# Second attention: masked scores negated on VectorE, and one exponential per head with the row minimum as its bias

## The diff under test

The mask's matmuls leave TensorE. VectorE reads each bank as soon as it is done and writes minus the score minus the mask to SBUF, then takes one minimum per head over all 16 heads and multiplies it with the row's factor. ScalarE applies 16 exponentials in place, one for each head, with the row's factor (now negative) as scale and the head's product as bias. The buffer that holds first the scores and then the probabilities exists twice, so the loops run two tiles per turn with fixed buffer numbers. On VectorE the layer norm of t+2 moves ahead of the output's normalisation.

```diff
-                    nc.vector.tensor_scalar(factor[:], any_c[:], 1.0, None, ALU.add)
+                    nc.vector.tensor_scalar(factor[:], any_c[:], 1.0, -1.0, ALU.add, ALU.mult)
...
-                sc = place(tmp, "c_sc", [P, HK])
-                ex = place(tmp, "c_ex", [P, HK])
+                sx = place(tmp, "c_sx", [P, 2, HK])
...
+                def steps(eng, step):
+
+                    for t in range(-1, 2):
+                        step(t, t % 2)
+                    with eng.Fori(1, T // 2 - 1) as k:
+                        for u in range(2):
+                            step(2 * k + u, u)
+                    for t in range(T - 2, T + 2):
+                        step(t, t % 2)
...
                         def scores(t):
                             pe.wait_ge(q_low, t + 1)
                             if later(t):
-                                pe.wait_ge(sub_done, t)
+                                pe.wait_ge(masked, NG * t)
...
-                                mm = nc.tensor.matmul(by_head(bank_cols(ps_s, h0, h1)), identb[:],
-                                                      bias_c[:, t, :].unsqueeze(1).to_broadcast([P, h1 - h0, NK]),
-                                                      start=False, stop=True, skip_group_check=True)
-                                if g >= 1:
-                                    mm.then_inc(scores_done, 1)
+                                mm.then_inc(scores_done, 1)
...
-                                                             ex[:, c * P:c * P + KROWS[c]], ident[:])
+                                                             sx[:, u, c * P:c * P + KROWS[c]], ident[:])
...
-                        def exps(t):
-                            act.wait_ge(sub_done, t + 1)
-                            if later(t):
-                                act.wait_ge(pT_done, 3 * t)
-                            nc.scalar.activation(ex[:], sc[:], ACT.Exp, scale=factor[:, bass.ds(t, 1)]).then_inc(exp_done, 1)
+                        def exps(t, u):
+                            act.wait_ge(min_done, t + 1)
+                            for h in range(H):
+                                x = sx[:, u, h * NK:(h + 1) * NK]
+                                op = nc.scalar.activation(x, x, ACT.Exp, bias=shut[:, h:h + 1], scale=factor[:, bass.ds(t, 1)])
+                            op.then_inc(exp_done, 1)
...
-                        def maxima(t):
-                            dve.wait_ge(scores_done, 2 * t + 1)
-                            nc.vector.tensor_reduce(mx[:, 0:12], ps_s[:, 0:2 * BANK].rearrange("p (g w) -> p g w", g=2)[:, :, 0:6 * NK]
-                                                    .rearrange("p g (h k) -> p g h k", k=NK), AX.X, ALU.max)
-                            dve.wait_ge(scores_done, 2 * t + 2)
-                            nc.vector.tensor_reduce(mx[:, 12:16], by_head(bank_cols(ps_s, 12, 16)), AX.X, ALU.max
-                                                    ).then_inc(max_done, 1)
-
-                        def subtract(t):
-                            dve.wait_ge(max_done, t + 1)
+                        def masked_scores(t, u):
+
+                            for g, (h0, h1) in enumerate(HEADS):
+                                dve.wait_ge(scores_done, NG * t + g + 1)
+                                if g == 0 and (not isinstance(t, int) or t >= 2):
+                                    dve.wait_ge(pT_done, 3 * (t - 1))
+                                nc.vector.scalar_tensor_tensor(out=by_head(sx[:, u, h0 * NK:h1 * NK]), in0=by_head(bank_cols(ps_s, h0, h1)),
+                                                               scalar=-1.0, in1=bias_c[:, t, :].unsqueeze(1).to_broadcast([P, h1 - h0, NK]),
+                                                               op0=ALU.mult, op1=ALU.subtract).then_inc(masked, 1)
+
+                        def minima(t, u):
+
+                            dve.wait_ge(masked, NG * (t + 1))
+                            nc.vector.tensor_reduce(mn[:], by_head(sx[:, u, :]), AX.X, ALU.min).then_inc(mn_out, 1)
+
+                        def shifted(t):
+
+                            dve.wait_ge(mn_out, t + 1)
                             if later(t):
                                 dve.wait_ge(exp_done, t)
-                            for n, (h0, h1) in enumerate(HEADS):
-                                op = nc.vector.tensor_tensor(by_head(sc[:, h0 * NK:h1 * NK]), by_head(bank_cols(ps_s, h0, h1)),
-                                                             mx[:, h0:h1].unsqueeze(2).to_broadcast([P, h1 - h0, NK]), ALU.subtract)
-                            op.then_inc(sub_done, 1)
+                            nc.vector.tensor_scalar(shut[:], mn[:], factor[:, bass.ds(t, 1)], -1.0, ALU.mult, ALU.mult
+                                                    ).then_inc(min_done, 1)
...
-                        def step(t):
+                        def step(t, u):
                             if valid(t):
-                                maxima(t)
+                                masked_scores(t, u)
                             if valid(t - 2):
                                 low_out(t - 2)
                             if valid(t):
-                                subtract(t)
+                                minima(t, u)
+                                shifted(t)
                             if valid(t + 1):
                                 low_q(t + 1)
+                            if valid(t + 2):
+                                front(t + 2)
...
                             if valid(t - 1):
                                 norm(t - 1)
-                            if valid(t + 2):
-                                front(t + 2)
```

More of the change, by code:

```diff
@@ L1336, in attention_c @@
                 q = place(tmp, "c_q", [P, DC, P])
-                mx, rs = place(tmp, "c_mx", [P, H]), place(tmp, "c_rs", [P, H])
+                mn, shut, rs = (place(tmp, "c_" + n, [P, H]) for n in ("mn", "shut", "rs"))
                 on = place(tmp, "c_on", [P, D])
@@ L1347, in attention_c @@
                 q_high = sem("c_q_high")
-                scores_done, max_done, sub_done, exp_done = (
-                    sem("c_" + n) for n in ("scores_done", "max_done", "sub_done", "exp_done"))
+                scores_done, masked, mn_out, min_done, exp_done = (
+                    sem("c_" + n) for n in ("scores_done", "masked", "mn_out", "min_done", "exp_done"))
+                NG = len(HEADS)
                 pT_done, pT_out, o_done, recip_done, on_done = (
@@ L1400, in scores, with probs @@
                                     if a < z:
-                                        split_product(nc, bank_cols(ps_s, a, z), [q[:, m, :] for q in qT],
-                                                      [k[:, m, b, (a - m * HC) * NK:(z - m * HC) * NK] for k in KB],
-                                                      first, False, skip_group_check=True)
+                                        mm = split_product(nc, bank_cols(ps_s, a, z), [q[:, m, :] for q in qT],
+                                                           [k[:, m, b, (a - m * HC) * NK:(z - m * HC) * NK] for k in KB],
+                                                           first, z == h1, skip_group_check=True)
                                         first = False
-                                mm = nc.tensor.matmul(by_head(bank_cols(ps_s, h0, h1)), identb[:],
-                                                      bias_c[:, t, :].unsqueeze(1).to_broadcast([P, h1 - h0, NK]),
-                                                      start=False, stop=True, skip_group_check=True)
-                                if g >= 1:
-                                    mm.then_inc(scores_done, 1)
-                        def probs(t, first, last):
+                                mm.then_inc(scores_done, 1)
+                        def probs(t, u, first, last):
                             pe.wait_ge(exp_done, t + 1)
@@ L1459, in step @@
                             if valid(t - 1):
-                                probs(t - 1, 0, 2)
+                                probs(t - 1, 1 - u, 0, 2)
                             if valid(t + 1):
@@ L1463, in step @@
                             if valid(t - 1):
-                                probs(t - 1, 2, 3)
+                                probs(t - 1, 1 - u, 2, 3)
                                 values(t - 1)
@@ L1467, in step @@
                                 out_product(t - 2)
-                        pipeline(pe, step, -1, 2, T - 2, T + 2)
+                        steps(pe, step)
                     @block.scalar
@@ L1488, in queries @@
                             if later(t):
-                                act.wait_ge(scores_done, 2 * t)
+                                act.wait_ge(scores_done, NG * t)
                             nc.scalar.activation(qT[0][:], q[:], ACT.Copy).then_inc(q_high, 1)
@@ L1533, in step @@
                             if valid(t):
```

(14 more changed lines are left out.)

## The computation

```python
def _L1_xattn_ref(Q, K, V, mask, Wq, bq, Wk, bk, Wv, bv, Wo, bo):
    q = _split_heads(Q @ Wq.T + bq)
    k = _split_heads(K @ Wk.T + bk)
    v = _split_heads(V @ Wv.T + bv)
    scores = jnp.einsum('bhqd,bhkd->bhqk', q, k) * NORM
    scores = scores + jnp.where(mask == 0, jnp.float32(-1000000000.0), scores)
    attn = jax.nn.softmax(scores, axis=-1)
    ctx = jnp.einsum('bhqk,bhkd->bhqd', attn, v)
    return ctx.transpose(0, 2, 1, 3).reshape(b, s, d) @ Wo.T + bo

x = x + _L1_xattn_ref(_layernorm(x), ctx_1024, ctx_1024, mask_Bx1xSxS2_ik1, ...)
```

## Where the time went without the edit

| | before |
|---|---|
| median of three runs | 1049.85 us (1047.98 to 1050.74) |
| the profiled execution: its time, its span | 1050.04 us, 1048.0 us |
| granted TensorE clock, mean of the span | 0.954 |
| busy, share of the span: TensorE, VectorE, ScalarE, GpSimd | 91%, 79%, 39%, 35% |
| mask products of the second attention (L1405) between 520 and 720 us | 69 recorded, mean 353 ns |

### One profiled run, no edit

How to read it: one execution, slowest core, us unless ns; L and a number is a source line. 1 busy time by engine, 2 the same in 40 slices (tenths; PEclk the granted TensorE clock), 3 DMA queues, 4 the chain that set the end, 5 groups by cost and what they waited for, 6 DMA issues and landing times. The chain is left out here.

```text
span 1048.0 us, 20647 instructions
## 1 busy us (share of the span) xinstructions
PE 950.4 (91%) x6246; PEld 846.2 (81%) x6246; DVE 825.8 (79%) x1602; ACT 408.1 (39%) x869; POOL 362.6 (35%) x307
## 2 busy tenths in 40 slices
PE   7969999977999997774879999999996899999997
PEld 5848999975899996663769999999984788888886
DVE  0769888865888885999957777777777999999985
ACT  3413333332333331223335555455552444444432
POOL 1423333351333333768320100100123544444542
PEclk9879999989999998988879999999997999999999
DMA  9320000000000004000000000000000000000000
GB/s 296 92 49 1 0 0 0 1 1 1 1 0 0 0 1 152 0 0 3 10 1 0 0 0 0 0 0 0 0 2 0 6 21 15 20 15 20 16 21 31
DMA packets 30028, 20.30 MB, mean 19 GB/s; under 512 B 15036, under 2 KB 28716, under 8 KB 29996
## 3 DMA queue, kind: packets, MB, share of 16 engines
q1 hardware_dynamic: 29996, 19.89, 6.7%
HBM read 15.37 MB, written 4.19 MB: 19 GB/s over the span
## 5 line engine op out<-in xcount | busy, mean ns | idle before, releaser
L1361 POOL TENSOR_TENSOR X<-X,crow 128x256 f32 (+1 forms) x32 | 23.4, 732 | 206.0 <-DVE xn L192 206.0
L658 POOL TENSOR_TENSOR pn<-ex,rs 128x1232 f32<-128x1232 f32 x32 | 72.0, 2252 | 57.3 <-DVE rs L607 57.3
L120 PE MATMUL a_ps_s<-M_high,xnT_high 128*128 (+2 forms) x192 | 83.7, 436 | 8.6 <-DVE sc L595 6.7
L1325 POOL TENSOR_TENSOR q_out<-q_grid,q_scale 128x960 f32<-128x960 f32 (+2 forms) x37 | 59.4, 1605 | 83.0 <-DVE q_grid L1315 73.3
L120 PE MATMUL d_ps_g<-wgu_high,xqT_high 128*128 128x512 f32 (+1 forms) x192 | 77.0, 401 | 11.8 <-DVE xqT_low L1673 11.8
L541 PE MATMUL a_ps_y<-VO_high,pT_high 128*128 (+1 forms) x320 | 80.0, 290 | 0.7 <-ACT pT_high L693 0.7
L1297 POOL TENSOR_TENSOR q_v<-q_in,q_inv 128x960 f32<-128x960 f32 (+2 forms) x37 | 61.5, 1662 | 54.4 <-DVE q_inv L1290 54.4
L541 PE MATMUL a_ps_y<-VO_low,pT_high 128*128 (+1 forms) x320 | 77.4, 281 | 0.0
L663 POOL TENSOR_TENSOR X<-X,bo 128x256 f32 (+1 forms) x32 | 23.7, 740 | 151.1 <-DVE xn L192 151.1
L1432 PE MATMUL c_ps_o<-VB,c_pT 128*128 (+4 forms) x640 | 74.2, 272 | 0.0
L1432 PEld LDWEIGHTS c_ps_o<-VB,c_pT 128*128 128x128 f32 (+1 forms) x640 | 74.0, 192 | 0.0
(11 more groups left out here) (222 smaller groups left out, 2909.0 us busy)
## 6 DMA issues: line engine op xcount, KB each, us to landing
X<-in_x SPq DMA_DIRECT2D x4, 1024.0 KB, 8.8
out<-X SPq DMA_DIRECT2D x32, 128.0 KB, 1.7
wnat<-in_ffn_gu SPq DMA_DIRECT2D x1, 1408.0 KB, 7.3
mask<-in_mask_a SPq DMA_DIRECT2D x4, 308.0 KB, 6.0
mask<-in_mask_c SPq DMA_DIRECT2D x4, 308.0 KB, 6.2
WkT<-in_L_WkT SPq DMA_DIRECT2D x2, 512.0 KB, 5.1
WvT<-in_L_WvT SPq DMA_DIRECT2D x2, 512.0 KB, 7.0
Wq<-in_L_Wq SPq DMA_DIRECT2D x1, 1024.0 KB, 9.9
```

The source lines that it names most:

```text
L120: nc.tensor.matmul(out, lh, rh, start=first, stop=False, **kw)
L658: nc.gpsimd.tensor_tensor(by_head(pn[:]), by_head(ex[:]), rs[:].unsqueeze(2).to_broadcast([P, H, NK]), ALU.mult).then_inc(norm_done, 1)
L1325: nc.gpsimd.tensor_tensor(blocks(span(i, qout[u][:])), blocks(span(i, grid[:])), spread(span(i, scale[u][:])), ALU.mult).then_inc(q_done, 1)
L1361: nc.gpsimd.tensor_tensor(X[:, t, :], X[:, t, :], crow[:], ALU.add).then_inc(bias_in, 1)
```

## Measured

Run time went up by 4.6%.

| | before | after |
|---|---|---|
| median | 1048.91 us (1046.45 to 1050.74, 4 runs) | 1097.11 us (1095.06 to 1099.30, 4 runs) |
| ratio after / before | | 1.0459, 95% interval 1.0440 to 1.0478 |
| span of the profiled execution | 1048.0 us | 1096.7 us |
| busy: TensorE, VectorE, ScalarE | 91%, 79%, 39% | 86%, 76%, 50% |

What follows compares the result with a forecast made beforehand. ScalarE was to become the bound in place of TensorE: about 1.2 us more per tile, 37 us over 31 tiles, plus some 4 us of drain, summed to 1091 us. It predicted 1090 us, between 1076 and 1102.

Steps and rivals of the forecast that it cites:

- TensorE was the bound before: Steady part of the second attention: TensorE, busy 192.76 of 200 us, sets the pace, one exponential every 7.78 us.
- would gain about 0.52 us per tile without the mask products: TensorE loses three mask products per tile, mean 353 ns: gain at most 1.06 us, put at 0.52 us by estimate.
- VectorE has room for the mask, the minimum and the shift: VectorE, busy 141 of 200 us, can take the swapped copies and reductions plus one small added instruction.
- A short exponential takes about 0.45 us: ScalarE, 77 columns, scale and bias: 0.45 us each, one start every 0.35 us, sixteen 5.7 us, 4.4 more per tile.
- The prediction's own rows: Profile rows for ScalarE's operand costs: 128 columns with one operand take 363 ns, 256 with two take 602 ns.
- ScalarE's turn becomes about 8.9 us: ScalarE becomes the bound: 7.78 - 3.27 + 4.4 = 8.9 us per tile, about 1.2 more with the handover; 37 us over 31 tiles.
- the handover: ScalarE's wait for TensorE between a tile's exponentials and its next work, included in the 1.2 us more per tile.
- The last tile's drain: End of the second attention: finishing the last tile adds some 4 us.
- The strongest way to the other side: Sixteen short exponentials overlap far more, under 4 us together: TensorE's 0.52 us over 32 tiles comes out, 1034 us; faster 0.06.
- The two terms that were too small: ScalarE's longer turns, 37 us over 31 tiles, and the last tile's drain, some 4 us.

## Afterwards

### Why the prediction was right, and where its sizes were off

The main cause of the outcome is ScalarE: sixteen exponentials of 77 columns, each with a scale and a bias per partition, take 5.58 us per tile where one of 1232 columns took 1.31. ScalarE had 3.27 us of idle time per tile, the extra is 4.27, and so ScalarE took the pace over from TensorE. It is shown from both sides. The old kernel with nothing but its exponential cut into sixteen with two operands took 1091.9 us in a single run, against 1049 before and 1097.1 after the change. The changed kernel with one exponential of 1232 columns in place of the sixteen, with the first head's bias for all heads, took 1031.9 us.

- **TensorE was the bound before, and would gain about 0.52 us per tile without the mask products.** Right, if a little small. With the exponential kept whole, the tiles of the changed kernel are 7.18 us apart where they were 7.76 on the mean: 0.58 us, and 17 us in all. (That kernel holds the rest of the change too; the mask products were not taken out alone.) After the change this gain is off the path, since TensorE waits for the exponentials (36.8 us in 200).
- **VectorE has room for the mask, the minimum and the shift.** Right. It is busy for 127 of 200 us, and for 157 in the changed kernel with one exponential, where the tiles come faster; the masked copy of 462 columns takes 630 ns, as the subtraction did.
- **A short exponential takes about 0.45 us, starts 0.35 us after the one before, and sixteen take 5.7 us.** Right: 443 ns, and 5.58 us for sixteen, which makes (5.58 - 0.44) / 15 = 0.34 us from start to start. Most of it is fixed: twice the columns add 65 ns. The old kernel cut into sixteen with the scale alone has 350 ns and 4.10 us, so the bias from memory adds 93 ns to each and 1.5 us to a tile. Without it the sixteen still fitted (1056.7 us), with it they did not. The prediction's own rows put a second operand at 129 ns (602 less 363 less 128 columns of 0.86 ns), 36 more than the 93 measured, where it spoke of some 30; its 0.45 us did not rest on that.

  The Trainium skill's page "ScalarE: Activation LUTs" (What ACT_TABLE_LOAD costs) gives about 93 ns for each pointer operand, as much for the overlap of neighbours, and 0.833 ns per column; the runs agree, with 93 ns (350 to 443), 0.10 us (443 ns long, 0.34 us apart) and 0.84 ns (65 ns for 77 columns).
- **ScalarE's turn becomes about 8.9 us, 1.2 more per tile with the handover.** The mechanism was right, the term a little small: a steady turn, from the start of one tile's exponentials to the next's, takes 9.07 us where it took 7.76, 1.3 more. The handover, which is what ScalarE waits for TensorE between one tile's exponentials and its next work, was put at less than 0.1 us of the 1.2. Behind the exponentials TensorE must first transpose the probabilities, and ScalarE waits 0.2 to 0.3 us for that in front of its copies of them, which it did not before. One turn cost more: in the second, TensorE waited 2.32 us for the exponentials, its granted clock was then 0.52 from 553 to 556 us, and the turn took 10.74 us. Over the 31 turns the loss is 42 us instead of 37.
- **The last tile's drain adds some 4 us.** Too small: its exponentials are 4.3 us longer, and the tail behind them, up to the next stage's first copy on ScalarE, is another 2.3 us longer, which the prediction had not seen. In the drain, when no new tile starts, TensorE waits for the exponentials, then its granted clock falls from 1.00 to 0.50, and the last tile's product with the values takes 4.32 us where it took 2.32. That the waits bring the clock down is not shown.
- **The strongest way to the other side, sixteen exponentials in under 4 us.** It did not happen in the change; with eight exponentials of two heads each they took 3.36 us, and the kernel 1038.2 us, faster than before. (0.52 us over 32 tiles would have made 1033 us, not 1034.)

The two terms that were too small explain why 1097 was measured where 1090 was forecast: 5 us in the turns, of which 1.7 in the second turn alone, and 2.3 in the tail.

### What to carry to other kernels

Before one long instruction is cut into many, multiply the count by the fixed part of an instruction, with its operands per partition counted one by one, and set the product against the engine's idle time per turn, not against its busy share: ScalarE was busy for 39% of the whole span, and its room of 3.27 us per tile was still too small for 4.27. Half as many instructions, or one operand less, were enough to keep it off the path in the steady part. A gain on the engine that bounds (0.58 us per tile here) is worth nothing in the turn in which another engine takes the bound over.

### What the runs showed of the hardware

The end of the stage, the drain of its last tiles, cost more than the longer exponentials explain. In the steady part after the change TensorE waited 1.6 to 1.7 us for the exponentials in each tile, and its granted clock stayed at 1.00 from 560 to 818 us. In the drain it waited 1.74 us for them, up to 817.66 us; by 820 us the clock was at 0.50, and the last two tiles' 20 matmuls each took 4.33 and 4.32 us instead of 2.32. The old kernel cut into sixteen with the scale alone showed the same in its drain, 0.50 from 782 us on, and the same tail of 13.3 us; so did the changed kernel with eight exponentials, 13.3 us. So exponentials that fit in the steady part still cost at the end of a stage: 1056.7 us against 1049.

What brings the clock down is open. Sixteen exponentials are not needed for it: in the changed kernel with one exponential of 1232 columns TensorE was idle for only 0.6 us between 756 and 758 us of its drain, and the granted clock fell too:

```profile
756.00:762.00 6.00, 5.42 (x36) 4.95 (x35) 4.01 (x10) 3.00 (x6) 3.90 (x1) 0.79 0.01 4
```

It was 0.50 from 760 to 762 us and back at 1.00 from 764 us on, so that the last tile's 20 matmuls took 2.32 us there; the tail was 11.8 us, 0.9 more than before the change.
